# A mixing normalisation in Bass: the fp32 copy in the tail computed on VectorE instead of ScalarE

## What was changed

VectorE computes the fp32 copy of a tile with a tensor_scalar (times rs, plus sh) right in front of its subtraction. ScalarE writes only the fp16 half and no longer waits for a buffer of the copy. A new semaphore orders VectorE's own copy and subtraction, and the two places that rewrite rs and sh wait for it as well.

```diff
@@ ScalarE, tail
-                        if kt >= 2:
-                            act.wait_ge(s_cs, c * 2 * KT + KT + kt - 1)
-                        for out in (xn_of(c)[:, 0, kt, :], both_of(c)[kt % 2]):
-                            ins = nc.scalar.activation(out, x1_of(c)[:, kt, :], ACT.Identity, bias=sh[:, 1, kt:kt + 1], scale=rs[:, 1, kt:kt + 1])
-                        ins.then_inc(s_x1n, 1)
+                        nc.scalar.activation(xn_of(c)[:, 0, kt, :], x1_of(c)[:, kt, :], ACT.Identity, bias=sh[:, 1, kt:kt + 1],
+                                             scale=rs[:, 1, kt:kt + 1]).then_inc(s_x1n, 1)
@@ VectorE, norm_shift
                 if c is not None:
                     after(dve, s_x1n, c * KT)
+                    after(dve, s_x1c, c * KT)
...
                 V.scalar_tensor_tensor(sh[:, which, :], gm[:, which, :], -1.0, rs[:, which, :], ALU.mult, ALU.mult).then_inc(s_gn, 1)
+                if c is not None:
+                    dve.wait_ge(s_gn, (e + 1) * GN)
@@ VectorE, tail
                 for q in range(KT):
                     if c is not None:
+                        V.tensor_scalar(both_of(c)[q % 2], x1_of(c)[:, q, :], rs[:, 1, q:q + 1], sh[:, 1, q:q + 1],
+                                        ALU.mult, ALU.add).then_inc(s_x1c, 1)
+                        dve.wait_ge(s_x1c, c * KT + q + 1)
                         dve.wait_ge(s_x1n, c * KT + q + 1)
                         V.tensor_tensor(xn_of(c)[:, 1, q, :], both_of(c)[q % 2], xn_of(c)[:, 0, q, :], ALU.subtract).then_inc(s_cs, 1)
@@ GpSimd, norm_scale
                 if c is not None:
                     after(pool, s_x1n, c * KT)
+                    after(pool, s_x1c, c * KT)
```

More of the change, by code:

```diff
@@ L332, in build @@
         s_x1n = sem("s_x1n")
+        s_x1c = sem("s_x1c")
         s_ost = [sem(f"s_ost{n}") for n in range(KT)]
```

## The computation

```python
x = x + _L0_conv_ref(_gn(x), ...)                 # group norm, in_proj, scan over permuted tokens, out_proj
x = x + _L1_conv_ref(_gn(x), weight, bias)        # group norm of that result, then a 1x1 conv 512 -> 512

def _gn(v, G=32, eps=1e-05):
    g = v.reshape(B_, G, C_ // G, H_, W_)
    m = jnp.mean(g, axis=(2, 3, 4), keepdims=True)
    s = jnp.var(g, axis=(2, 3, 4), keepdims=True)
    return ((g - m) / jnp.sqrt(s + eps)).reshape(v.shape)

def _L1_conv_ref(x, weight, bias):
    return jnp.einsum('oi,nihw->nohw', weight, x) + bias[:, 0][None, :, None, None]
```

## The kernel as it stood

| what | value |
| --- | --- |
| time, median of 3 runs | 1485.81 us (1484.0 to 1493.23) |
| the profiled execution's own time | 1483.71 us |
| its span | 1481.9 us |
| TensorE (PE) busy | 1241.9 us, 84% |
| VectorE (DVE) busy | 812.3 us, 55% |
| ScalarE (ACT) busy | 714.2 us, 48% |
| GpSimd (POOL) busy | 427.7 us, 29% |
| mean granted TensorE clock | 0.934 of full speed |
| L1105, ScalarE's normalised tiles, in the chain that ended last | 0.5% of the span |

### Profiler output for the unedited kernel

The page is one execution under the profiler, slowest core; times in us unless marked ns, Lnnn a source line. Parts: engine busy times, 40 slices in busy tenths (PEclk is TensorE's granted clock), DMA queues, the critical chain, the costliest instruction groups (busy, mean ns, idle before and its releaser), DMA issues. The chain is left out here.

```text
span 1481.9 us, 16040 instructions
## 1 busy us (share of the span) xinstructions
PE 1241.9 (84%) x5453; PEld 633.5 (43%) x5453; DVE 812.3 (55%) x1193; ACT 714.2 (48%) x977; POOL 427.7 (29%) x451
## 2 busy tenths in 40 slices
PE   1785557899889898988989898988989888997997
PEld 0342433445345453545344454545445443553443
DVE  5855665556573746555573746655664543454233
ACT  3354444445663277245663277245654454425324
POOL 0062613304611082203711082205520162105200
PEclk9876768999999999999999999999999998997998
DMA  6116352201831055201831056302830073201002
GB/s 249 59 50 215 110 158 54 57 29 65 282 73 46 1 190 188 79 5 49 275 90 48 0 186 191 85 0 70 289 72 33 12 257 75 65 29 58 29 1 85
DMA packets 83168, 144.81 MB, mean 98 GB/s; under 512 B 25504, under 2 KB 58288, under 8 KB 80944
## 3 DMA queue, kind: packets, MB, share of 16 engines
q1 hardware_dynamic: 69392, 109.46, 23.4%
q0 software_dynamic: 12288, 34.68, 7.2%
q10 hardware_dynamic: 1440, 0.05, 0.1%
HBM read 92.19 MB, written 51.98 MB: 97 GB/s over the span
## 5 line engine op out<-in xcount | busy, mean ns | idle before, releaser
L804 PE MATMUL c_ps<-u_xs,out_w 128*128 128x512 f32 x512 | 234.9, 614 | 40.1 <-DVE u_xs L1499 40.1
L628 PE MATMUL c_ps<-xn,in_w 128*128 128x512 f16 x448 | 171.8, 383 | 23.2 <-ACT gr L1036 21.3
L1055 ACT ACTIVATE gr<-c_ps,out_b 128x512 f32<-128x512 f32 x64 | 44.0, 687 | 279.1 <-PE c_ps L804 279.1
L629 PE MATMUL c_ps<-xn,in_w 128*128 128x512 f16 x448 | 171.6, 383 | 0.0
L630 PE MATMUL c_ps<-xn,in_w 128*128 128x512 f16 x448 | 171.4, 383 | 0.0
L804 PEld LDWEIGHTS c_ps<-u_xs,out_w 128*128 128x128 f32 x512 | 99.2, 197 | 161.7 <-issue 127.0
L1687 POOL DMA_INDIRECT rows<-rows_sb,idx_a x128 | 153.6, 1200 | 33.1 <-issue 28.4
L1628 POOL DMA_INDIRECT yg<-y_rows,idx_c x128 | 148.2, 1158 | 37.8 <-issue 36.8
L628 PE MATMUL a_ps<-decay,in_w 128*128 128x512 f16 x256 | 101.5, 396 | 33.4 <-ACT u_xs L974 18.0
L1607 POOL TENSOR_TENSOR rs<-gv,cst 128x4 f32<-128x4 f32 (+1 forms) x11 | 15.0, 1363 | 391.7 <-DVE gv L1289 391.7
L1658 POOL TENSOR_TENSOR w_own<-w_end,cst 128x256 f32<-128x256 f32 x16 | 10.0, 622 | 391.7 <-DVE w_end L1436 391.7
(11 more groups left out here) (214 smaller groups left out, 2341.1 us busy)
## 6 DMA issues: line engine op xcount, KB each, us to landing
xp<-rows SPq DMA_DIRECT2D x16, 1092.0 KB, 7.5
xa<-in_x SPq DMA_DIRECT2D x8, 2048.0 KB, 9.7
y_rows<-xp SPq DMA_DIRECT2D x16, 1024.0 KB, 4.6
x<-in_x SPq DMA_DIRECT2D x28, 512.0 KB, 4.8
rows_sb<-c_rows SPq DMA_DIRECT2D x56, 256.0 KB, 4.8
out<-x SPq DMA_DIRECT2D x28, 512.0 KB, 3.0
xn<-in_in_w SPq DMA_DIRECT2D x1, 2048.0 KB, 7.7
rows<-rows_sb,idx_a POOLq DMA_INDIRECT x128, 3.0
```

The costliest lines, as they stand in the source:

```text
L628: nc.tensor.matmul(out, w[:, 0, kt, cols], hi[kt], start=kt == 0, stop=False)
L629: nc.tensor.matmul(out, w[:, 0, kt, cols], lo[kt], start=False, stop=False)
L804: mm = nc.tensor.matmul(c_ps[c_bank(c, use)][:, :], out_w[:, kt, m * P:(m + 1) * P], u[:, kt, :], start=kt == 0, stop=kt == KT - 1)
L1055: nc.scalar.activation(rt[:, m % 2, :], c_ps[c_bank(c, use)][:, :], ACT.Silu, bias=out_b[:, m:m + 1]).then_inc(c_out[c_bank(c, use)], 1)
```

## Measured

Change in run time: +0.41%.

The changed kernel takes 1489.82 us (median of 8 runs, 1488.46 to 1496.26), the kernel before 1485.77 us beside it (8 runs). The ratio is 1.0041 with a 95% interval of 1.0022 to 1.0060: slower by 0.4%, clear of noise, where 4 us less had been forecast.

The account below looks back on a forecast made before the run. TensorE, busy for 84% of the span, was taken to bound the kernel. Gains of 6, 1.4 and 1 us less losses of 3 and 1.4 made 4 us less: 1482 us, range 1474 to 1491.

Parts of the forecast that it names:

- The 6 us in the full tails: Six full tails: ScalarE's load falls below TensorE's pace, so most of TensorE's 8.6 us row-copy waiting goes, about 6 us won.
- ScalarE's share of the chain, 7 us: Whole kernel: the chain of waits gives ScalarE's tiles 0.5% of the span, 7 us, about all that can be won.
- the 3.0 us that the prediction took for TensorE's own: Six full tails: TensorE's own time per tile is 3.0 us; ScalarE's load falls from 3.2 to about 2.3 us.
- The 1 to 2 us "in total from the scatters' lead" in the full tails: Full tails: VectorE's copy fills gaps GpSimd uses, taking 1 to 2 us in total from the scatters' lead; 1.4 in the sum.
- The gathers of the second-last tail, put back "by about 3 us": Second-last tail: VectorE's copy fills GpSimd's gaps, so gathers the next mixing waits for come about 3 us later.
- That GpSimd's instruction waits out VectorE's subtraction: Tails: while VectorE subtracts, GpSimd's gather takes 1.96 us instead of 0.94 and moves on in VectorE's gaps.
- The last two tails, first product 1.1 us earlier and 2.14 against 2.26 us per tile: Last two tails: copy and ScalarE's tile run side by side, pace barely changes; about 1.4 and 1 us won.
- The strongest way to the other side: All 8 tails: VectorE's copies delay scatter and gather 3 us each, 24 us against 8 won, 1502 us; over 1% slower 0.08.

## Afterwards

### Why the prediction was wrong

**The main cause.** The change made the tails of the five full rounds shorter (172.5 to 159.1 us in all, from VectorE's shift values through the last product of the batch element to the start of the next round's front). But the front, where TensorE projects the next element and VectorE runs its conv, is held by GpSimd. Its scatters run on from the tail; the load of an x tile stands behind the rows that wait for the last scatter, and eight gathers and the copy that VectorE's low half and conv wait for come after them on GpSimd's list. GpSimd didn't get faster, it got slower: VectorE's loop in the tail leaves it fewer gaps in which its scatters are issued, the last one ends 1.4 us later on average, counted from VectorE's shift values, and the copy behind the gathers 1.1 us later. So the time won in the tail became waiting in the front (VectorE for GpSimd's copy 31.0 to 47.4 us, TensorE for ScalarE's evictions 17.0 to 26.8), and behind the longer single wait TensorE ran at 1.2 GHz. The fronts grew from 123.2 to 142.3 us, more than was won. The runs bear on each part: without VectorE's copies the changed kernel took 1482.3 us in place of 1489.8, though by the traces more of that lies behind the five full rounds (5.4 us) than in their tails and fronts (2.7); with TensorE's wait filled by useless matmuls 1487.9 us, a difference that is not clear of noise; with the rows' load later and GpSimd's copies in front of its gathers it took 1481.3 us, 13 less than with the rows' load later alone (1494.5), and the old kernel in the same order 1484.9, so that no loss by the change is left in that order. Part of that evening out is the old kernel's own: it took 1476.4 us with the rows' load later alone.

**The 6 us in the full tails** (of TensorE's 8.6 us of waiting for the row copies, "so most of this goes, say 6 us"). The wait went entirely. This is the step that failed: time that TensorE doesn't wait in the tail was counted as time won, though what it needs next, in the front, comes off GpSimd's list at a time that TensorE does not set. The five tails gave 13.4 us, 6.3 of them waiting as forecast and 7.1 by a higher clock, and the fronts took 19.1. That ScalarE's share of the chain, 7 us, "is about all that can be won" did not hold for the tails either: their period per tile fell from 3.2 to 2.6 us, below the 3.0 us that the prediction took for TensorE's own. In the old kernel the fronts already held waits of ScalarE for the x tile (24.8 us) and of VectorE for GpSimd's copy (31.0 us), more than the whole gain at stake; the sum went by TensorE's waits alone, of which only 17.0 us showed there.

**The 1 to 2 us "in total from the scatters' lead" in the full tails.** Mis-sized: the last scatter comes 0.7 to 2.1 us later in the five rounds, 6.9 us in all, and there was no lead left. TensorE's first wait of the mixing, counted from the shift values, ends 5.8 us later in the five rounds, and by the run without the copies about half of the scatters' delay is theirs.

**The gathers of the second-last tail, put back "by about 3 us".** It went the other way. From the shift values to GpSimd's first gate behind the gathers it took 14.0 us before and 13.3 after. The timeline of that tail after the change:

```profile
1352.53 1.23 DVE L1544 TENSOR_TENSOR xf<-wide,xf 128x1024 f16<-128x1024 f32 x1
1352.92 1.68 POOL L1633 DMA_INDIRECT yg<-y_rows,idx_c  x1 [0.30 <-issue]
...
1354.51 1.23 DVE L1544 TENSOR_TENSOR xf<-wide,xf 128x1024 f16<-128x1024 f32 x1
1354.90 1.68 POOL L1633 DMA_INDIRECT yg<-y_rows,idx_c  x1 [0.30 <-issue]
```

GpSimd passes one gather per tile of VectorE's loop, before and after. The loop's period fell from 2.26 to 1.98 us (1352.53 to 1354.51), so the gathers went faster, not slower. That GpSimd's instruction waits out VectorE's subtraction was right. The Trainium skill, page "SBUF — State Buffer", section "Who interferes with whom", describes such waiting as an exclusive lock for a whole instruction, and the trace agrees: in a full tail of after a scatter that started 0.17 us into a subtraction took 1.92 us and ended 0.86 us after it, nearly the 0.96 us of one that starts beside no subtraction. The same section tells of a probe in which a tensor_tensor did not stall DMA work; the subtraction is a tensor_tensor, and here it held up the instructions that issue the scatters and gathers.

**The last two tails, first product 1.1 us earlier and 2.14 against 2.26 us per tile.** Right in kind: TensorE's first wait in the second-last tail fell from 5.3 to 4.3 us, the period to 1.98 us. From the second-last tail's shift values to the end it is 145.5 us before and 145.1 after, 0.4 us won. The forecast was 2.4 us won and 3 lost to the gathers.

**The clock** wasn't in the sum. Before, two of the five fronts show matmuls at 0.61 us behind TensorE's wait; after, all five do, 8 to 14 of them. One of after:

```profile
903.70 0.61 PE L629 MATMUL a_ps<-decay,in_w 128*128 128x512 f16 x1 [4.95 <-ACT u_xs L975]
904.10 0.63 PE L630 MATMUL a_ps<-wide,in_w 128*128 128x512 f16 x1
904.53 0.63 PE L631 MATMUL a_ps<-decay,in_w 128*128 128x512 f16 x1
...
909.89 0.38 PE L629 MATMUL a_ps<-decay,in_w 128*128 128x512 f16 x1
```

They stand 0.43 us apart in place of 0.22. In the tails the clock went the other way: in three of the five before, matmuls at 1.2 GHz followed a wait of 2.1 us for a row copy, and that wait is gone. The Trainium skill, page "TensorE: Matmul & The Clock Gate", section "HAM oscillation — how this bites in real kernels", describes the same: a wait in each turn of a loop puts TensorE back to 1.2 GHz every time. With the wait filled by useless matmuls the clock stayed at 1.00 in three of the five fronts, and two of them were 1.2 and 1.5 us shorter, as that would have it.

**The strongest way to the other side** named the mechanism, GpSimd held back by 0.81 us per copy until TensorE waits for it, and set it at 3 us a tail in all eight tails, 1502 us. The last scatter came 1.4 us later, half of that, in five rounds, and the loss stayed at 0.4%. The range of 1474 to 1491 us holds the time near its upper edge, but not by the prediction's account: that kept the tails' gain but for 1 to 2 us, where the fronts took all of it.

Open: the mixing stretches, which the change doesn't touch, took 4.9 us more in the changed kernel's trace, and 13.8 and 10.1 us more than before in the changed and the old kernel with both reorders. TensorE's time at 1.2 GHz accounts for it (about 20, 38 and 34 us against 10). The clock falls behind waits that all these kernels have, in some rounds and not in others of the same kernel, so one trace of each doesn't tell whether the change makes a fall likelier. Nor was GpSimd's order changed alone, with the rows' load where it was.

### What to carry to other kernels

Before a wait of the busiest engine in one stage is booked as a gain, follow the next stage's first waits of every engine: if one of them ends at a time that another engine's list sets, the gain is paid out there as waiting, and a longer single wait can cost TensorE its clock on top. Work moved onto VectorE with tiles in SBUF is also paid by GpSimd, and where GpSimd issues scatters or gathers one by one, the period of VectorE's loop and its gaps are to be read from the timeline: in one tail here a busier VectorE with a shorter period made GpSimd faster, in the others slower. The order of such a list is a lever of its own, but it has to be timed: putting two copies in front of the gathers brought the changed kernel 13 us and cost the old one 8.6, both on top of the later rows' load.

### What the runs showed of the hardware

VectorE's subtraction (two fp32 inputs in SBUF, fp16 out, 1.23 us) holds up GpSimd's indirect DMA instructions: 0.94 us alone, 1.96 us when issued at the start of one. In the second-last tail, where both run loops, GpSimd did one instruction per period of VectorE's (2.26, then 1.98 us), so a faster VectorE loop made GpSimd faster though VectorE had fewer gaps. Loads of 2.2 MB in front of a 0.5 MB one cost the waiting engine 3.4 to 6.2 us a round in the kernel before, and issuing them later was worth 0.6% of the whole kernel by itself. TensorE's clock did not fall behind every wait of one length: after 2.8 us of waiting in the kernel before, seven matmuls took 4.96 us in one round and nine took 4.12 us in the next.
